# A four-layer graph network kernel: centred projections in the output stage, an earlier numerator in the message pass, and half of the factor fetch in the key count

## The chip, the cores and the metric

The kernel runs on one core of a Trainium2 chip. The metric is the device time of one execution in microseconds; the time before is the median of three runs.

## What is computed

Four layers over one graph, 50,000 nodes and 25,000 edges with 128 features, each added to its input behind a layer norm and a ReLU. Cut to what the change touches:

```python
h = max(layernorm(x), 0)
# layer 0: attention. agg is the weighted sum over the edges of a node
out = (agg + gat_bias) @ proj_w.T + proj_b
x = x + layernorm(out) * ln_gamma + ln_beta
h = max(layernorm(x), 0)
# layer 1: message pass. mish(x) = x * tanh(softplus(x))
e = mish(h[src] + edge_attr @ W_e_k + W_e_b)
agg = segment_sum(e, dst);  x = x + mlp((1 + eps) * h + agg)
h = max(layernorm(x), 0)
# layer 2: factor edges
msg = relu(concat(h[src], factors[dst]) @ Wm + bm)
agg = segment_sum(msg, src);  x = x + h + relu(concat(h, agg) @ Wc + bc)
h = max(layernorm(x), 0)
# layer 3: graph edges
agg = segment_sum(edge_weight * (h @ weight)[dst], src)
x = x + layernorm(elu(agg + bias)) * ln_gamma + ln_beta
```

## The kernel before, in words

The program is a row of stages, each a function with a block of its own: an instruction stream per engine, joined by semaphores. A stage ends when every engine has run out of its stream, and only then does the next begin. In order: prepare (weights are loaded and folded), count_keys (the tables by which the edges are sorted), attention_inputs, attention_edges, attention_outputs (the output stage), message_edges (the message pass), mlp, factor_edges, graph_edges. Nodes go in 98 blocks of 512 (four tiles of 128), edges in 49 groups of 512.

Within a stage, each engine runs pipelined(eng, stages, count, unroll). Step tau calls each listed function in the listed order, and a function with lag k works on block tau - k. The order in this list is the engine's order. done(eng, sem, g, before) makes the engine wait until block g - before has passed sem, so done(..., g) is a true dependence and done(..., g, 2) says that a double buffer is free again. A helper such as stats4 or normalise4 makes four instructions, one a tile.

prepare loads 34 arrays on SyncE's queue, one DMA each; VectorE then works in steps that each wait for the one before: sums of weights, and biases split into three bf16 parts (c0, bc and b3) which a matmul with ones adds into PSUM. The row lone is the last layer's result for a node without edges.

count_keys builds one-hot rows of the keys on VectorE and ScalarE (hots, square), counts them on TensorE, 49 steps, then copies hirow out of PSUM and signals kept, and last makes the pointer table jump. SyncE waits for kept, stores hirow twice, waits for jump and stores it.

Fetch brings the factor rows of the edges in order: two gathers of 128 rows by GpSimd into prows (four buffers), and a store to t_factors by SyncE. All of it lies in the output stage.

The output stage for a block: load the attention sum (ga, 256 KB), transpose it in four matmuls (psT), copy on ScalarE (gT), project in four matmuls onto a bias (psO), statistics on VectorE (first, aggregate1), root on ScalarE (deviation1), inverse and offset (scale, offset), normalise on ScalarE (y), gain and second on VectorE (times g0, plus xb), where xb is x (256 KB) plus be0, made on GpSimd (shift). Then the statistics of the sum (stats2, aggregate2, deviation2, finish, finish_offset) and a store of 260 KB. The fetch moves 2 x 128 KB beside it, 1028 KB a block in all.

The message pass: GpSimd gathers node rows, ScalarE normalises them (node), TensorE adds the edge's product (product, psZ), ScalarE makes the argument (zb) and the exponential (ex), VectorE the numerator (num), ScalarE the logarithm (ln) and inverse (den), VectorE the message and a running sum; TensorE transposes back (psB), ScalarE copies out (evacuate_act) and GpSimd scatters. Beside it, the edges' places by source are looked up: TensorE's lookups into psL, VectorE's picks from it, two tiles before and two behind the second call.

The factor edges: gathers on GpSimd, lone on GpSimd (two additions a group that make the output of every node as if it had no edge, od), the rest on VectorE, ScalarE and TensorE as before. SyncE stores od in store_dense before it comes to the stores of the step and the loads of the next.

## Time and profile before

| what | value |
|---|---|
| time before, median of 3 runs | 4667.67 us (4665.16 to 4667.76) |
| the profiled execution, its own time | 4676.38 us |
| its span, first to last instruction | 4674.5 us |
| granted TensorE clock, mean | 0.763 |
| TensorE busy | 3073.9 us, 66% |
| VectorE busy | 3438.1 us, 74% |
| ScalarE busy | 2262.1 us, 48% |
| GpSimd busy | 3064.1 us, 66% |
| moved | 635.90 MB, 136 GB/s |

PE is TensorE's matmuls and PEld its weight loads, DVE is VectorE, ACT ScalarE, POOL GpSimd and SPq SyncE's queue. Busy time leaves out waits, and the issue of DMAs on SyncE. A row of an engine may name, in brackets, how long it sat idle before and what ended that. PEclk and the clock are the TensorE clock that was granted, as a share of 2.4 GHz; its lower level is 1.2 GHz. No engine is busy for three quarters of the span, so the page alone names no bound; the stages do.

### The profile page before, as it was taken

Reading aid. Unit: us, or ns where it says so; the run is one execution under the profiler, and the core shown is the slowest. Engines: PE = TensorE matmul, PEld = TensorE weight load, DVE = VectorE, ACT = ScalarE, POOL = GpSimd, SP = SyncE. Lnnn points to the kernel's source line nnn. Section 1 sums busy time; section 2 is a strip of 40 time slices with the busy share of each in tenths; the row PEclk is TensorE's granted clock in tenths of the full one; section 3 lists DMA queues with packets and bytes.
Section 4 is the critical chain, followed back from the end, with each engine's and each line's share of the span. In section 5 each row is a group of like instructions: output and inputs, shape, how many; then the busy total and the mean of one; then the engine's idle time right before and its main releaser. Section 6 shows DMA issues by size and latency. Waiting matters only on the chain. (4 is left out here: it accounts for less than half of the span.)

```text
span 4674.5 us, 82854 instructions
## 1 busy us (share of the span) xinstructions
PE 3073.9 (66%) x16592; PEld 2380.2 (51%) x16592; DVE 3438.1 (74%) x12977; ACT 2262.1 (48%) x5302; POOL 3064.1 (66%) x2748
## 2 busy tenths in 40 slices
PE   4688855455555666646666759999999677743332
PEld 3477743222222444435555548888888455532231
DVE  6799967777776799955656548888887588855554
ACT  5777741111111455546656546666666343345444
POOL 0044447777776677736666657777776777667777
PEclk9899975555555665568888879999999788855555
DMA  2199963333332666632333224444443788732232
GB/s 26 45 307 308 306 211 95 85 91 94 95 95 61 198 215 217 216 92 63 73 72 76 68 87 150 155 152 152 153 151 127 199 235 234 211 71 68 65 68 57
DMA packets 779164, 635.90 MB, mean 136 GB/s; under 512 B 307584, under 2 KB 588415, under 8 KB 779060
## 3 DMA queue, kind: packets, MB, share of 16 engines
q1 hardware_dynamic: 703796, 499.13, 37.3%
q0 software_dynamic: 75264, 135.68, 11.0%
q8 instruction: 29, 0.48, 0.0%
q14 instruction: 75, 0.61, 0.0%
HBM read 356.51 MB, written 288.47 MB: 138 GB/s over the span
## 5 line engine op out<-in xcount | busy, mean ns | idle before, releaser
L1379 POOL DMA_INDIRECT F_got<-t_att,F_index x392 | 455.8, 1163 | 143.2 <-issue 118.3
L680 POOL DMA_INDIRECT t_by_dst<-A_prec,A_place x196 | 197.6, 1008 | 453.4 <-DVE A_prec L649 421.4
L1223 PE MATMUL C_psO<-k_w,C_r 128*128 128x128 f32 x3136 | 366.2, 275 | 0.0
L1223 PEld LDWEIGHTS C_psO<-k_w,C_r 128*128 128x128 f32 x3136 | 358.0, 192 | 0.0
L1388 POOL DMA_INDIRECT t_sum_dst<-F_rows,F_goal x196 | 212.6, 1085 | 194.1 <-ACT F_rows L1363 147.9
L711 POOL DMA_INDIRECT B_prows<-in_factors,B_pindex x196 | 220.3, 1124 | 132.4 <-DVE B_pindex L702 84.5
L1406 POOL DMA_INDIRECT G_got<-t_x,G_index x196 | 234.4, 1196 | 104.3 <-DVE G_index L1289 57.7
L1379 POOL DMA_INDIRECT J_got<-t_x,J_index x196 | 221.6, 1131 | 105.7 <-issue 56.8
L667 POOL DMA_INDIRECT C_prec<-t_ptr,C_pindex x196 | 230.2, 1174 | 81.9 <-issue 41.8
L1379 POOL DMA_INDIRECT F_got<-t_x,F_index x196 | 211.8, 1080 | 97.1 <-issue 58.2
L1422 PE MATMUL J_psK<-k_ident,J_rec 128*128 128x128 f32 x196 | 53.2, 427 | 296.9 <-ACT J_kr L1445 277.9
L1200 PE MATMUL C_psH<-C_hT,k_w1h 128*128 128x512 f32 x784 | 248.2, 398 | 0.0
L1388 POOL DMA_INDIRECT t_gat<-F_rows,F_goal x196 | 199.7, 1019 | 72.7 <-issue 58.6
L1388 POOL DMA_INDIRECT out_x<-J_rows,J_goal x196 | 206.6, 1054 | 59.8 <-issue 54.3
L2050 PE MATMUL F_psV<-k_ident,F_v 128*8 128x128 f32 x196 | 49.6, 407 | 295.2 <-DVE F_m L1972 255.5
L680 POOL DMA_INDIRECT t_by_src<-C_prec,C_place x196 | 199.9, 1020 | 46.3 <-issue 35.8
L579 PE MATMUL F_psL<-F_count,F_hot_t 128*128 128x256 f32 x784 | 216.9, 427 | 0.0
L1571 PE MATMUL F_psZ<-F_bT,k_we 128*128 128x512 f32 x98 | 69.0, 788 | 211.3 <-ACT F_bT L1531 211.3
L579 PE MATMUL A_psL<-A_count,A_hot_t 128*128 128x256 f32 x784 | 202.4, 381 | 0.0
L530 DVE SCALAR_TENSOR_TENSOR F_scr<-k_iota,k_key,F_psL 128x256 bf16<-128x256 f32 x196 | 90.4, 480 | 147.2 <-PE F_psL L579 142.9
L307 ACT ACTIVATE J_h<-J_got 128x128 f32<-128x128 f32 x196 | 80.7, 482 | 240.3 <-DMA J_got<-t_x,J_index 240.1
L1422 PEld LDWEIGHTS J_psK<-k_ident,J_rec 128*128 128x128 f32 x196 | 35.0, 217 | 313.4 <-issue 294.3
(318 smaller groups left out, 11200.5 us busy)
## 6 DMA issues: line engine op xcount, KB each, us to landing
t_att<-A_o SPq DMA_DIRECT2D x98, 288.0 KB
t_x<-B_xo SPq DMA_DIRECT2D x98, 260.0 KB, 2.1
C_x<-t_x SPq DMA_DIRECT2D x98, 260.0 KB, 2.7
t_x<-C_xo SPq DMA_DIRECT2D x98, 260.0 KB
t_x<-C_xp SPq DMA_DIRECT2D x98, 260.0 KB, 2.1
G_xd<-t_x SPq DMA_DIRECT2D x98, 260.0 KB, 4.5
A_x<-in_x SPq DMA_DIRECT2D x98, 256.0 KB
t_gat<-A_o SPq DMA_DIRECT2D x98, 256.0 KB
```

Source lines behind the costliest of these rows:

```text
L307: last = nc.scalar.activation(out[:, j, 0:D], src[:, j, 0:D], func, bias=shift(j), scale=scale(j))
L530: nc.vector.scalar_tensor_tensor(self.scr[:, m % 2, j, :], s["iota"][:, :], s["key"][:, k, 2, bass.ds(g * n + j, 1)], self.psL[:, j % 2, 0 ...
L579: last = nc.tensor.matmul(self.psL[:, j % 2, 0:LO], self.hot_t[:, b, half, j * P:(j + 1) * P], self.count[:, b, half, :], start=(half == 0 ...
L667: self.nc.gpsimd.indirect_dma_start(self.rec[:, m, j, 2:3], None, self.pointers, bass.IndirectOffsetOnAxis(ap=self.index[:, m, j:j + 1], a ...
L680: self.nc.gpsimd.indirect_dma_start(self.table, bass.IndirectOffsetOnAxis(ap=self.place[:, m, j:j + 1], axis=0), self.rec[:, m, j, :], Non ...
L711: self.nc.gpsimd.indirect_dma_start(self.rows[:, m, j, :], None, self.table, bass.IndirectOffsetOnAxis(ap=self.index[:, m, j:j + 1], axis= ...
L1200: last = nc.tensor.matmul(psH[:, k], w[left][:, k * P:(k + 1) * P], hT[:, b, right], start=(i == 0), stop=(i == 2))
L1223: last = nc.tensor.matmul(psO[:, j * P:(j + 1) * P], r[:, b, k, j * P:(j + 1) * P], w["w2"][:, k, :], start=(k == 0), stop=(k == 3))
L1379: nc.gpsimd.indirect_dma_start(self.got[k][:, m, j, :], None, x, bass.IndirectOffsetOnAxis(ap=self.index[:, m, k, j:j + 1], axis=0), bound ...
L1388: nc.gpsimd.indirect_dma_start(target, bass.IndirectOffsetOnAxis(ap=self.goal[:, m, j:j + 1], axis=0), self.rows[:, m, j, :], None, bounds ...
L1406: self.nc.gpsimd.indirect_dma_start(self.got[0][:, m, j, :], None, x, bass.IndirectOffsetOnAxis(ap=self.index[:, m, 0, j:j + 1], axis=0), ...
L1422: last = self.nc.tensor.transpose(self.psK[:, j * P:(j + 1) * P], self.rec[:, m, j, self.key:self.key + 1].to_broadcast([P, P]), self.iden ...
```

## The change

Five edits, in one go.

1. prepare is gone as a stage. Its loads, its arithmetic and its memsets move into count_keys. Seven loads go first (keys), the others behind them (loads); the count waits for keys alone, and the arithmetic stands behind the pointer work on VectorE.
2. Fetch takes one gather of 128 rows a step, reads its index from ints directly, and stores 64 KB a step. 98 steps stand in count_keys, SyncE's part behind its wait on kept and the stores of hirow, and ahead of the pointer store; 98 steps stay in the output stage. GpSimd's streams of both are unrolled (straight).
3. The output stage. The projection's weights and c0 have their mean over the outputs taken off in advance, so that psO has mean zero; squares with a sum on ScalarE give the variance. A second projection with weights and bias times g0 (projg, c0g) goes into psG, and one multiply-add a tile on VectorE makes psG * rs + xb. Statistics of psO, their aggregation, the offset, the normalisation, gain and second are gone. Lags are shorter.
4. In the message pass, numerator and weigh_argument move ahead of clip, flags and the second picks in VectorE's order.
5. In the factor edges, lone moves from GpSimd to VectorE, behind offset.

```diff
 def count_keys
+        keys = [(s["ints"][:, 0, :], a["src_col"]), (s["ints"][:, 1, :], a["dst_col"]), (s["iota"][:, :], a["iota"]), (w["ident"][:, :], a["ident"]),
+                (s["rec"][:, :, 2:4], a["rec_col"]), (s["iotap"][:, :], a["iotap"]), (s["tri"][:, :, :], a["tri"])]
+        loads = [(w["hmask"][:, :], a["hmask"]), (w["expand"][:, :], a["expand"]),
...
+        fe = Fetch(ph, w, s, a["factors"], t["factors"], 0, TILES - NBLK)
         @block.sync
+            for into, source in keys:
+                sp.dma_start(into, source).then_inc(keyed, 16)
+            for into, source in loads:
+                sp.dma_start(into, source).then_inc(loaded, 16)
             for table in (t["by_dst"], t["by_src"]):
                 sp.dma_start(table[EPAD:SROWS, 0:REC], a["sentinel"]).then_inc(cleared, 16)
             sp.wait_ge(kept, 1)
             for k, table in enumerate((t["hi_src"], t["hi_dst"])):
                 sp.dma_start(table.rearrange("o (h c p) -> c (o h) p", h=2, p=P), hirow[0:HALF, k]).then_inc(cleared, 16)
+            pipelined(sp, [(fe.store(sp), 0)], fe.count, 4)
+            fe.end(sp)
             sp.wait_ge(pointed, 6)
+        @block.gpsimd
+        def _(pool):
+            limit = pool.to_reg(NPAD - 1)
+            pool.wait_ge(keyed, 16 * len(keys))
+            straight([(fe.gather(pool, limit), 0)], fe.count)
+            fe.end_pool(pool)
         @block.vector
+            dve.wait_ge(keyed, 16 * len(keys))
             nc.vector.tensor_copy(s["iotab"][:, :], s["iota"][:, :])
...
             nc.vector.tensor_tensor(jump[:, :, :], jump[:, :, :], node[:, :, :], ALU.add).then_inc(pointed, 2)
+            dve.wait_ge(loaded, 16 * len(loads))
...
+            for name, gained in (("proj", "projg"), ("c0", "c0g")):
+                then(nc.vector.bn_stats(bst[:, :], w[name][:, :]))
+                then(nc.vector.bn_aggr(bmv[:, :], bst[:, :]))
+                then(nc.vector.tensor_scalar(w[name][:, :], w[name][:, :], bmv[:, 0:1], None, ALU.subtract))
+                then(nc.vector.tensor_tensor(w[gained][:, :], w[name][:, :], w["g0"][:, :], ALU.mult))
+            for name in ("c0", "c0g", "bc", "b3"):
...
 class Fetch, gather
             reused(pool, self.kept[m], q * 16)
             self.ph.apart(pool)
-            for j in range(PAIR):
-                self.nc.gpsimd.indirect_dma_start(self.rows[:, m, j, :], None, self.table,
-                                                  bass.IndirectOffsetOnAxis(ap=self.index[:, m, j:j + 1], axis=0),
-                                                  bounds_check=limit, oob_is_err=True).then_inc(self.fetched[m], 16)
+            self.nc.gpsimd.indirect_dma_start(self.rows[:, m, :], None, self.table,
+                                              bass.IndirectOffsetOnAxis(ap=self.s["ints"][:, 1, g + self.first:g + self.first + 1], axis=0),
+                                              bounds_check=limit, oob_is_err=True).then_inc(self.fetched[m], 16)
 def attention_outputs
-            pipelined(sp, [(load, 0), (load_x, 4), (fe.store(sp), 4), (store, 9)], NBLK, 4)
+            pipelined(sp, [(load, 0), (load_x, 2), (fe.store(sp), 3), (store, 7)], NBLK, 4)
...
-                done(pool, s_st2, g, 2)
+                done(pool, s_x1, g, 2)
                 nc.gpsimd.tensor_tensor(xb[:, b], x[:, m], ...)
-            pipelined(pool, [(fe.gather(pool, limit), 1), (shift, 6)], NBLK, 4)
+            straight([(fe.gather(pool, limit), 0), (shift, 4)], NBLK)
...
+            def combine(g, q, m):
+                done(dve, s_mmg, g)
+                done(dve, s_inv1, g)
+                done(dve, s_xb, g)
+                for j in range(SLOTS):
+                    last = nc.vector.scalar_tensor_tensor(xo[:, m, j, 0:D], psG[:, m, j], rs[:, b, j:j + 1], xb[:, b, j], ALU.mult, ALU.add)
+                last.then_inc(s_x1, 1)
...
-            pipelined(dve, [(scale, 5), (finish, 8), (offset, 5), (finish_offset, 8), (fe.indices(dve), 0), (second, 7), (gain, 6), (stats2, 7), (first, 3), (aggregate2, 7), (aggregate1, 3)], NBLK, 4)
+            pipelined(dve, [(scale, 4), (finish, 6), (combine, 5), (finish_offset, 6), (stats, 5), (aggregate, 5)], NBLK, 4)
...
+            def square(g, q, m):
+                for j in range(SLOTS):
+                    last = nc.scalar.activation(sq[:, b, j], psO[:, b, j], ACT.Square, accum_out=ss[:, b, j:j + 1])
+                last.then_inc(s_sq, 1)
...
-            pipelined(act, [(deviation2, 8), (evacuate, 1), (normalise, 5), (deviation1, 4)], NBLK, 4)
+            pipelined(act, [(deviation1, 4), (deviation2, 6), (evacuate, 1), (square, 3)], NBLK, 4)
...
+            def project_gained(g, q, m):
+                done(pe, s_x1, g, 4)
+                biased4(nc, psG[:, m], w["c0g_parts"], w["ones"])
+                for j in range(SLOTS):
+                    last = nc.tensor.matmul(psG[:, m, j], gT[:, b, j * P:(j + 1) * P], w["projg"][:, :], start=False, stop=(j == SLOTS - 1))
+                last.then_inc(s_mmg, 1)
-            pipelined(pe, [(project, 2), (turn, 0)], NBLK, 4)
+            pipelined(pe, [(project, 2), (project_gained, 2), (turn, 0)], NBLK, 4)
 def message_edges
-            pipelined(dve, [(ph.indices(dve), 0), (pl.picks(dve, (0, 1)), 3), (mish, 5), (scan, 5), (clip, 3), (ph.flags(dve, ph.s_scan), 3), (pl.picks(dve, (2, 3)), 3), (ph.goals(dve), 3), (numerator, 4), (weigh_argument, 4), (pl.keep(dve), 3), (pl.hots(dve), 1)], GROUPS, 4)
+            pipelined(dve, [(ph.indices(dve), 0), (pl.picks(dve, (0, 1)), 3), (mish, 5), (scan, 5), (numerator, 4), (weigh_argument, 4), (clip, 3), (ph.flags(dve, ph.s_scan), 3), (pl.picks(dve, (2, 3)), 3), (ph.goals(dve), 3), (pl.keep(dve), 3), (pl.hots(dve), 1)], GROUPS, 4)
 def factor_edges
-            pipelined(pool, [(ph.fetch(pool, t["x2"], [s_xh]), 0), (lone, 2)], GROUPS, 4)
+            pipelined(pool, [(ph.fetch(pool, t["x2"], [s_xh]), 0)], GROUPS, 4)
...
-                            (offset, 7), (stats, 6), (shift, 6), (aggregate, 6)], GROUPS, 4)
+                            (offset, 7), (lone, 2), (stats, 6), (shift, 6), (aggregate, 6)], GROUPS, 4)
```

## Rows read from the trace of the kernel before

**Rows 1.** Windows: us, busy PE, PEld, DVE, ACT, POOL, PEclk, DMA share, GB/s.
```profile
209.00:665.00 456.00, 370.31 (x2354) 319.31 (x2352) 426.33 (x2552) 341.27 (x785) 197.59 (x196) 0.97 0.95 290
...
1535.00:2040.00 505.00, 315.05 (x1280) 229.88 (x1280) 467.24 (x2263) 244.62 (x688) 347.77 (x297) 0.59 0.66 207
2040.00:2745.00 705.00, 459.13 (x2250) 371.96 (x2250) 403.20 (x1271) 406.54 (x784) 421.68 (x390) 0.84 0.30 67
```

**Rows 2.** Timeline, first two stages: start us, duration us, engine, work.
```profile
15.73 14.16 SPq L125 DMA_DIRECT2D k_iota<-in_iota  x1
...
33.55 0.23 DVE L135 TENSOR_SCALAR w_away<-k_b 128x128 f32<-128x128 f32 x1 [31.42 <-DMA k_tri<-in_tri]
...
48.77 0.29 DVE L175 TENSOR_TENSOR k_lone<-w_baru,k_be 128x128 f32<-128x128 f32 x1
...
50.82 0.23 DVE L347 CAST k_iotab<-k_iota 128x256 bf16<-128x256 f32 x1
...
190.85 0.38 SPq L339 DMA_DIRECT2D t_hi_src<-H_hirow  x1
...
204.31 0.40 SPq L341 DMA_DIRECT2D t_ptr<-H_jump  x1
...
208.25 2.05 PE L552 MATMUL A_psC<-k_start,k_ident 128*128 128x512 f32 x2 [9.40 <-PEq L79]
```

**Rows 3.** Timeline at the graph edges' start: the fourth gather and who needs it.
```profile
4114.73 1.01 POOL L1379 DMA_INDIRECT J_got<-t_x,J_index  x1 [0.30 <-issue]
...
4117.36 1.65 ACT L307 ACTIVATE J_h<-J_got 128x128 f32<-128x128 f32 x4 [10.49 <-DMA J_got<-t_x,J_index]
```

**Rows 4.** Landing of the store of factor rows, all 98, in the output stage.
```profile
DMA to landing us min/median/max: 2.6/3.1/4.6
```

**Rows 5.** Groups of the output stage by line: busy, mean ns, idle before.
```profile
L307 ACT ACTIVATE B_y<-B_psO,B_nm,B_rs 128x128 f32<-128x128 f32 x392 | 147.5, 457 | 81.9 <-DVE B_nm L917 81.9
...
L917 DVE SCALAR_TENSOR_TENSOR B_nm<-B_mv,B_rs 128x4 f32<-128x4 f32 x98 | 97.4, 994 | 0.1
...
L293 DVE BATCH_NORM_STATS2 B_st<-B_xo 128x6 f32<-128x128 f32 x392 | 84.4, 275 | 0.0
...
L300 DVE BATCH_NORM_AGGREGATE B_mv<-B_st 128x2 f32<-128x6 f32 x784 | 65.7, 153 | 2.2 <-DVE B_st L293 1.4 <-issue 0.3
...
L979 ACT ACTIVATE B_sd<-B_mv,k_eps 128x4 f32<-128x4 f32 x98 | 29.1, 297 | 152.6 <-DVE B_mv L300 152.6
```

**Rows 6.** Timeline of TensorE in the output stage, a slow and a fast block.
```profile
1701.10 0.58 PE L287 MATMUL B_psO<-k_c_parts,k_ones 3*128 3x512 bf16 x1 [1.46 <-ACT B_y L307]
...
1701.61 2.07 PE L996 MATMUL B_psO<-k_proj,B_gT 128*128 128x128 f32 x8
...
1705.92 0.37 PE L287 MATMUL B_psO<-k_c_parts,k_ones 3*128 3x512 bf16 x1 [1.38 <-ACT B_y L307]
...
1706.22 1.16 PE L996 MATMUL B_psO<-k_proj,B_gT 128*128 128x128 f32 x8
```

**Rows 7.** Message pass: the longest wait, 2100 to 2650 us, then a timeline.
```profile
ACT F_ln L1548 <- DVE F_num L1495: 219.9, 41, 6.2
...
2310.95 0.59 ACT L1531 ACTIVATE F_bT<-F_psE 128x512 f32<-128x512 f32 x1
...
2317.78 0.60 PE L1432 MATMUL F_psB<-k_ident,F_sums 128*128 128x128 f32 x4
...
2320.80 0.57 ACT L1363 ACTIVATE F_rows<-F_psB 128x512 f32<-128x512 f32 x1
...
2324.69 0.59 ACT L1531 ACTIVATE F_bT<-F_psE 128x512 f32<-128x512 f32 x1
```

**Rows 8.** Factor edges: two rows of the timeline, then 100 us by window.
```profile
3863.55 2.31 POOL L1637 TENSOR_TENSOR G_od<-G_xd,k_lone 128x512 f32<-128x512 f32 x2
3863.92 1.98 DVE L1289 CAST G_index<-G_rec 128x4 int32<-128x4 f32 x1 [1.50 <-DMA G_nxt<-t_by_src]
...
3800.00:3900.00 100.00, 73.51 (x364) 51.72 (x363) 81.89 (x187) 40.08 (x99) 79.20 (x68) 0.86 0.84 235
```

301 lines of the change are left out of this document (128 added, 173 removed).

## The prediction, made before the changed kernel ran

> **What bounds the kernel now.** I read the page first for the span, then the busy time by stage, then for each stage that the change touches its groups, its waits and a stretch of its timeline. The nine stages run one after the other, so each is a sum of its own. The rows by stage [rows 1] show three that matter: the attention inputs (209 to 665 us) with transfers at 0.95 of their time and a TensorE clock of 0.97, the output stage (1535 to 2040) with VectorE at 467 of 505 us, and the message pass (2040 to 2745) where TensorE, the busiest, has 459 of 705 us. Whoever sees 57 to 65% busy on every engine has a ring of waits to look for.
>
> The start [rows 2]: the loads are issued on SyncE, and behind the load of the 8-byte records (k_rec) the next issue takes 14.16 us. VectorE's weight arithmetic runs from 33.55, released by the last load, to 49.06. The count's first VectorE work behind its loads (k_iotab) stands at 50.82, the store of hirow at 190.85, the pointer store at 204.31, and the next stage's first matmul at 208.25.
>
> The output stage: TensorE's bias matmuls of one block and the next start at 1701.10 and 1705.92, a block each 4.82 us [rows 6], and VectorE works 467/98 = 4.8 us a block [rows 1]. It is the bound. In it, the offset of four numbers takes 994 ns on average [rows 5].
>
> The message pass: 41 waits in the 550 us asked for, so 13.41 us a group, and in each ScalarE stands 5.4 us (219.9 in all) for the numerator [rows 7].
>
> The factor edges: 68 GpSimd instructions in 100 us, six a group, are 8.8 us a group, with transfers at 0.84 [rows 8].
>
> **The factor fetch and the key count.** The new order of loads puts the key count's seven first: rec is the fifth. The 32nd load was issued at 15.73, so an issue is 0.48 us and rec leaves near 2.7 and takes 0.7. The same 14.2 us stall follows, to 17.6; VectorE was released 3.7 us after the stall's end (29.89 to 33.55), which gives 21.3, and k_iotab at 21.4 us in place of 50.8. Everything in the loop comes 29.4 us earlier: the hirow store at 161.5.
>
> But SyncE's program has the wait on kept before the loop of fe.store, and VectorE gives kept only behind the whole loop of hots. The gather has four buffers. So four gathers go out early and GpSimd then stands, from the fifth on, until SyncE's first store, at 161.5 + 2 x 0.42 = 162.3 us. Queued behind that waiting SyncE are all 98 stores, and behind the last of them the pointer store, which the stage's end needs. So the fetch does not lie in the count: 94 of 98 gathers come after it.
>
> What one costs: GpSimd issues a gather each 1.31 us (1.01 and 0.30 idle), and the fourth's rows are there 1.62 us after its issue ends (4117.36 less 4115.74) [rows 3]. The store of factor rows lands 2.6 to 4.6 us after issue, median 3.1, with 128 KB in a busy stage [rows 4]; here it is half the size on idle engines, so I take 2.6. A buffer's round is 1.01 + 1.62 + 0.1 + 2.6 + 0.1 = 5.43 us for four, 1.36 each. From the fifth at 162.3 + 2.6 + 0.1 = 165.0: 93 x 1.36 = 126.5, then 2.6 for the last gather and 2.7 for its store, 296.8; pointer store; and 3.94 us to the next stage as now (204.31 to 208.25): 300.7 against 208.25, **+93 us**. Bounds: 1.31 a gather gives +88; a store of 3.1 us, 1.48 a gather, gives +105.
>
> The weights' arithmetic (33.55 to 49.06, 15.5 us on VectorE before) and the added centring and c0g, some 20 more operations at about 0.26 us, come behind the pointers on VectorE, 175 to 196 us. The fetch covers them to 297; without that cover they cost 21 us. The loads of the weights lie under the count.
>
> **The output stage.** VectorE loses the first statistics (4), their aggregation, the offset with its 0.99 us, the gain, the second addition at 0.7 each and the index copy; it gains four multiply-adds of 128x128 from PSUM. Left: two reciprocals and an offset at 0.15 to 0.18 each; four multiply-adds, as four statistics of the same width take 84.4/98 = 0.86 us, 0.9; four statistics 0.86; four aggregations 0.34 (65.7/784 each) [rows 5]; one wait for ScalarE's root, 0.30 and two wake-ups: 2.9 us a block. ScalarE trades four normalisations (147.5/98 = 1.5 us) for four squares of the same shape with a sum. What the sum costs no row shows for ScalarE: nothing, or up to 0.2 each: the nearest rows of so short an operation are 153 ns for an aggregation on VectorE and 297 for a root of four numbers on ScalarE [rows 5]. With the evacuation (0.58, as its like in [rows 7]) and two roots (0.5) that is 2.6 to 3.4 us; I take 3.2. TensorE does the transposes and two projections. In the fast stretch a projection with its bias is 1.46 us (1705.92 to 1707.38), in the slow one 2.58 (1701.10 to 1703.68) [rows 6]; four transposes at full clock are 0.60 [rows 7]. So 3.5 us a block at 2.4 GHz and 6.4 at 1.2. GpSimd: one gather and one shift, 1.3 + 1.3, 2.6. Transfers: 0.66 x 5.15 = 3.4 us a block before for 1028 KB; 900 KB now, 3.0. TensorE at 3.5 is the highest; a stage that has it at 81% busy is granted 0.97 [rows 1], and at 90% here I expect the same. Real stages sit a little above their highest engine: 3.75 us. 97 x (4.82 - 3.75) = **-104 us**; bounds 3.4 (-138) and 4.82 (0).
>
> Of VectorE against GpSimd the factor edges show a row: GpSimd's addition starts at 3863.55, and VectorE's cast of four numbers, started at 3863.92, takes 1.98 us and ends with it [rows 8]. The offset in the output stage, 994 ns, has the same look, so finish_offset, of the same shape, may be held as well when the shift on GpSimd has started first, at about 1 us more a block. I let it go free: it is issued directly behind the last multiply-add, and the shift that could hold it waits for that one's end. [...]
>
> **The message pass.** Ahead of picks, the numerator needs only the exponential, which ScalarE has made 0.5 us after bT; the logarithm then need not wait. What is late next is the evacuation of psB, which waits for TensorE's transposes back. From bT's end (2311.54) to their end (2318.38) is 6.84 us; from there ScalarE does the evacuation, the inverse, the columns, the copy and bT: 2320.80 to 2325.28, 4.48 [rows 7]. With a wake-up 11.40 us a group against 13.41. GpSimd: 421.7/390 + 0.30 = 1.38 a DMA, eight a group, 11.05, just below. 48 x 2.01 = **-97 us**; bounds 11.05 (-113) and 12.5 (-44), if look-ups or picks come late.
>
> **The factor edges.** GpSimd loses 2.3 us of addition a group and the wait for the index behind it. VectorE gains 2 x 0.69 and loses the 1.8 us that the cast is held: 7.2 - 1.8 + 1.4 = 6.8 us. TensorE 6.5. Transfers 0.84 x 8.8 = 7.4, at 0.95 of the time 7.8. I take 8.2: 48 x 0.6 = **-29 us**; bounds 7.8 (-48) and 9.2 (+20), if the later addition on VectorE delays the stores that SyncE waits for.
>
> **Sum**: 93 - 104 - 97 - 29 = -137. The profiled execution took 4676.38 us about a span of 4674.5, 0.2% over the median 4667.67; the stages' differences carry over: 4667.67 - 137 = 4531 us.
>
> **Rivals.**
> 1. As forecast, 4490 to 4575: 0.48.
> 2. The output stage gets another bound near 4.2 us: the held offset (2.9 + 1.1 = 4.0 on VectorE) or costlier sums on ScalarE. For it: the 994 ns. Against: the order of issue above. -60 for -104: 4575. 0.17.
> 3. The message pass stops at 12.5 us on another wait: 4584. For it: its TensorE look-ups wait for picks that now come later on VectorE. Against: the picks of the second pair wait for TensorE's look-ups anyway, and the moved work fits ahead of these. 0.12.
> 4. Both stop short and the factor edges give 10: 93 - 60 - 44 - 10 = -21, 4647. 0.12.
> 5. The fetch does lie in the count (the change does what its name says): the stage ends at 196 us, 12 earlier than now, in place of 93 later: 4426. Against: SyncE's order. 0.05.
> 6. Slower: TensorE stays at 1.2 GHz in the output stage, now with the doubled projection on its path: 6.4 us a block, +153 for -104: 4788. It decides from 5.16 us a block (4.82 + 33/97) on. For it: the clock there is 0.59 now. Against: TensorE then waits for nothing, and the stage at 0.97 is 81% busy. 0.06. The Trainium skill, TensorE: Matmul & The Clock Gate, Part 4: PE-mode transpose, says that transposes do not bring the clock up. By that rule only the projections would count, most of TensorE's time here either way; the attention inputs, with transposes in their mix, had 0.97.
>
> A measurement of this kernel can tell about 0.2%, 9 us. Faster 0.89 (cases 1, 2, 3, 5 and 0.07 of 4), within 0.03, slower 0.08 (case 6 and the worst of 4). Range 4470 to 4625: it leaves out 5, 6 and three quarters of 4, 0.20.
>
> **What would show it.** Gathers of factor rows (prows) in the first stage: four before some 10 us into the count, the rest from 163 to 292 at about 1.36 us; the next stage's first matmul at 301. The output stage at 3.75 us a block with a clock over 0.9, and finish_offset near 0.16 us. In the message pass no wait of the logarithm for the numerator, a wait of the evacuation for psB in its place, 11.4 us a group. In the factor edges no cast of 2 us. Wrong if a gather of the first stage takes over 1.6 us, or if either of the two large stages keeps its present pace.

## The result and the profile after

The changed kernel takes 4409.84 us (median of four runs, 4407.5 to 4414.33) against 4666.41 for the kernel before on the same chip: a ratio of 0.9452, 95% interval 0.9436 to 0.9469. That is 257 us less, where 137 were forecast; the time lies below the range. The profiled span is 4405.8 us. Three of four terms are off, all in the same direction:

| stage, first to last | before | after | change | forecast |
|---|---|---|---|---|
| start to next stage's first matmul | 208.25 | 302.32 | +94 | +93 |
| output stage, first load to last offset | 488.4 | 334.8 | -154 | -104 |
| message pass, first to last exponential | 646.6 | 521.6 | -125 | -97 |
| factor edges, first to last sum of a group (`add`, into G_rows) | 418.1 | 343.8 | -74 | -29 |

They sum to -259. The spans differ by 269; the last 10 us lie in the other stages and between them, no part over about 5. The recorded expectations call the sum of a group in the factor edges its residual.

**The start.** The timeline of the changed kernel: SyncE's queue, then GpSimd, VectorE, SyncE, GpSimd, SyncE and TensorE, each in its own fence; they answer to [rows 2].

```profile
2.88 0.69 SPq L261 DMA_DIRECT2D k_rec<-in_rec_col  x1
3.61 13.94 SPq L261 DMA_DIRECT2D k_iotap<-in_iotap  x1
```

```profile
26.40 1.07 POOL L707 DMA_INDIRECT H_prows<-in_factors,k_ints  x1 [0.31 <-issue]
```

```profile
21.00 0.29 DVE L291 CAST k_iotab<-k_iota 128x256 bf16<-128x256 f32 x1 [18.62 <-DMA k_tri<-in_tri]
```

```profile
161.13 0.38 SPq L268 DMA_DIRECT2D t_hi_src<-H_hirow  x1
...
162.09 8.08 SPq L716 DMA_DIRECT2D t_factors<-H_prows  x7
```

```profile
164.52 1.01 POOL L707 DMA_INDIRECT H_prows<-in_factors,k_ints  x1 [137.06 <-DMA t_factors<-H_prows]
```

```profile
293.81 0.39 SPq L272 DMA_DIRECT2D t_ptr<-H_jump  x1
```

```profile
302.32 1.19 PE L558 MATMUL A_psC<-k_start,k_ident 128*128 128x512 f32 x1 [125.08 <-PEq L79]
```

Read it as a relay. The stall of 14 us behind k_rec's load is the old one, earlier; k_iotab stands at 21.00 (forecast 21.4). The fourth gather is issued at 26.40, and the fifth has [137.06 <-DMA t_factors] in front of it: it waits for its buffer, and the store that frees it leaves SyncE only at 162.09, behind the store of hirow. Then the gathers come each 1.34 us on average (the last starts at 288.7), the pointer store goes out at 293.81 behind the last factor store, and the next stage follows. The 125.08 us in front of that matmul are charged to TensorE's queue: idle time has to be followed to what is late, not read off.

**The stages by window** (busy PE, PEld, DVE, ACT, POOL, then clock, DMA share and GB/s), to be held against [rows 1]: the output stage and the message pass.

```profile
1625.00:1966.00 341.00, 322.20 (x2156) 248.27 (x2156) 270.60 (x1470) 214.69 (x1079) 225.86 (x196) 0.97 0.84 265
1975.00:2550.00 575.00, 415.85 (x2250) 327.14 (x2250) 394.76 (x1269) 412.94 (x784) 430.96 (x390) 0.92 0.35 82
```

**The output stage.** VectorE is down from 467 us to 270.60 and TensorE is the busiest, with 322.20 of 341 at a clock of 0.97 where it had 0.59. One block and the start of the next on TensorE's timeline:

```profile
1782.64 0.39 PE L185 MATMUL B_psO<-k_c_parts,k_ones 3*128 3x512 bf16 x1
1782.96 1.16 PE L974 MATMUL B_psO<-k_proj,B_gT 128*128 128x128 f32 x8
1784.05 0.39 PE L185 MATMUL B_psG<-k_c0g_parts,k_ones 3*128 3x512 bf16 x1
1784.37 1.16 PE L982 MATMUL B_psG<-k_projg,B_gT 128*128 128x128 f32 x8
1785.36 0.60 PE L179 MATMUL B_psT<-k_ident,B_ga 128*128 128x128 f32 x4
1785.89 0.38 PE L185 MATMUL B_psO<-k_c_parts,k_ones 3*128 3x512 bf16 x1
```

Bias, projection, bias, projection, transposes, and the next block's bias at 1785.89, 3.25 us behind this one's. No row has an idle time in brackets. The steps from start to start are 0.32, 1.09, 0.32, 0.99 and 0.53; the durations overlap the next start. The groups of 100 us of this stage (busy, mean ns, idle before):

```profile
L945 ACT ACTIVATE B_sq<-B_psO 128x128 f32<-128x128 f32 x124 | 32.4, 284 | 0.0
...
L945 ACT ACTIVATION_READ_ACCUMULATOR B_sq<-B_psO 128x1 f32 x124 | 26.9, 217 | 0.0
...
L928 DVE SCALAR_TENSOR_TENSOR B_xo<-B_mv,B_xo 128x4 f32<-128x4 f32 x31 | 4.9, 159 | 0.0
```

The squares' sums show as a read of 217 ns each, a row of its own. The last offset (L928) is 159 ns: in this stage it was not held.

**The message pass.** Groups of 2050 to 2450 us, 36 turns of the loop:

```profile
L1374 POOL DMA_INDIRECT t_sum_dst<-F_rows,F_goal x143 | 168.4, 1178 | 43.6 <-issue 41.8 <-DVE F_index L1275 1.8
...
L1534 ACT ACTIVATE F_ln<-F_num,k_two 128x512 f32<-128x512 f32 x36 | 26.1, 725 | 21.3 <-DVE F_num L1481 21.3
```

The logarithm (L1534) waits 21.3 us for the numerator in 36 groups, against 219.9 in 41 [rows 7]. GpSimd's idle time before the scatters is "issue" nearly throughout: the 0.30 us that each step between two of its transfers has. Its timeline, and VectorE's beside it:

```profile
2263.23 1.02 POOL L1374 DMA_INDIRECT t_sum_dst<-F_rows,F_goal  x1 [0.30 <-issue]
2264.55 1.60 POOL L1374 DMA_INDIRECT t_sum_dst<-F_rows,F_goal  x1 [0.30 <-issue]
...
2267.81 0.97 POOL L1374 DMA_INDIRECT t_sum_dst<-F_rows,F_goal  x1 [0.30 <-issue]
```

```profile
2264.06 1.28 DVE L1502 TENSOR_TENSOR_SCAN F_sums<-F_flag,F_sums,F_msg 128x512 f32<-128x512 f32 x1
```

One of the four scatters takes 1.60 us and the others 0.97 to 1.05. It is the one with most of VectorE's scan beside it. From 2150 to 2240 us there are eight such scatters, of 1.38 to 1.89 us, each with 0.7 us or more of a scan beside it; no other scatter there has more than 0.26.

The stage's average hides its pace. Where the loop is full, from the ninth exponential to the forty-fifth, a group takes 13.64 us before (2174.96 to 2666.12) and 11.33 after (2080.38 to 2488.45). At the two ends, where parts of the loop have not yet begun or have run out, it is less: the first seven groups fell from 95.5 to 69.4 us together and the last four from 46.4 to 34.3.

**The factor edges.** A window of 200 us and the index group from 100 us:

```profile
3550.00:3750.00 200.00, 156.07 (x882) 111.40 (x881) 184.66 (x511) 98.75 (x243) 132.95 (x108) 0.96 1.05 283
```

```profile
L1275 DVE CAST G_index<-G_rec 128x4 int32<-128x4 f32 x13 | 2.2, 166 | 6.1 <-DMA G_nxt<-t_by_src 6.0
```

The cast of the index is down from 1.98 us [rows 8] to 166 ns, the transfers' share is 1.05 at 283 GB/s where it was 0.84 at 235 [rows 8], and VectorE is busy 184.66 of 200 us. A group takes 343.8/48 = 7.16 us.

### The profile page after: what moved, and what is told of

Same layout as the page of the kernel before. It is cut to its first block and busy times, and to the rows that moved or that the text cites. A ratio compares the mean times of both kernels' runs of the same rounds, so it can differ in the third digit from the quotient of the medians.

```text
span 4405.8 us, 84033 instructions
## 1 busy us (share of the span) xinstructions
PE 2997.1 (68%) x17474; PEld 2329.5 (53%) x17474; DVE 3214.4 (73%) x12307; ACT 2240.0 (51%) x5694; POOL 2943.8 (67%) x2650
## 5 line engine op out<-in xcount | busy, mean ns | idle before, releaser
L1374 POOL DMA_INDIRECT t_sum_dst<-F_rows,F_goal x196 | 226.7, 1157 | 66.2 <-issue 57.1
L707 POOL DMA_INDIRECT H_prows<-in_factors,k_ints x98 | 100.0, 1020 | 189.3 <-DMA t_factors<-H_prows 138.8
L585 PE MATMUL F_psL<-F_count,F_hot_t 128*128 128x256 f32 x784 | 197.3, 396 | 4.5 <-DVE F_scr L536 2.3
L1430 ACT ACTIVATE F_kr<-F_kr 128x1 f32<-128x1 f32 x98 | 19.4, 198 | 354.5 <-PE F_psK L1408 354.5
L2064 PE MATMUL F_psB<-k_ident,F_sums 128*128 128x128 f32 x196 | 92.9, 474 | 146.0 <-DVE F_sums L1991 146.0
```

Of the source, the lines that this page charges most:

```text
L585: last = nc.tensor.matmul(self.psL[:, j % 2, 0:LO], self.hot_t[:, b, half, j * P:(j + 1) * P], self.count[:, b, half, :], start=(half == 0 ...
L707: self.nc.gpsimd.indirect_dma_start(self.rows[:, m, :], None, self.table, bass.IndirectOffsetOnAxis(ap=self.s["ints"][:, 1, g + self.first ...
L1374: nc.gpsimd.indirect_dma_start(target, bass.IndirectOffsetOnAxis(ap=self.goal[:, m, j:j + 1], axis=0), self.rows[:, m, j, :], None, bounds ...
L2064: nc.tensor.transpose(ph.psB[:, j * P:(j + 1) * P], ph.sums[:, m % 2, j * P:(j + 1) * P], w["ident"][:, :])
```

## The experiments

All times stand against the kernel before on the same chip. Since the medians move by 8 us between chips, I compare ratios: the changed kernel has 0.9452, and 0.001 is 4.7 us. Intervals reach 0.0017 to either side, so differences under about 10 us are read from the stage's own rows.

| run | median us | ratio | against the changed kernel |
|---|---|---|---|
| e1_store_behind_fetch | 4321.24 | 0.9246 | -96 |
| e2_message_old_order | 4550.03 | 0.9731 | +130 |
| e3_lone_on_gpsimd | 4496.6 | 0.9616 | +77 |
| e4_fetch_in_output_stage | 4373.29 | 0.9357 | -44 |
| e5_no_bias_psG | 4409.86 | 0.9436 | -7 |
| e6_message_dve_extra | 4431.0 | 0.9484 | +15 |
| e7_factor_operand_on_act | 4410.98 | 0.9441 | -5 |
| e8_store_and_operand | 4306.6 | 0.9214 | -111 |
| e9_all_fetch_in_count | 4411.13 | 0.9446 | -3 |
| e10_all_in_count_no_bias | 4410.39 | 0.9444 | -4 |
| e11b_bias_twice | 4436.87 | 0.9502 | +23 |
| e12_fewer_bytes_factor_edges | 4386.89 | 0.9394 | -27 |
| e13_message_pool_extra | 4414.82 | 0.9452 | 0 |
| e14_old_output_stage | 4541.49 | 0.9727 | +128 |
| e15_three_scatters | 4364.34 | 0.9353 | -46 |
| e16_fewer_bytes_copy_on_vector | 4388.13 | 0.9400 | -24 |

### The key count: does the fetch cost 94 us because of SyncE's order?

```
-            sp.wait_ge(kept, 1)
-            for k, table in enumerate((t["hi_src"], t["hi_dst"])): ...
             pipelined(sp, [(fe.store(sp), 0)], fe.count, 4)
             fe.end(sp)
+            sp.wait_ge(kept, 1)
+            for k, table in enumerate((t["hi_src"], t["hi_dst"])): ...
```

> SyncE's wait for the record and its store of the rows are moved behind the loop that stores the fetched factors; nothing else changes. In the changed kernel the fifth gather waits until 137.06 us for a factor store, because SyncE issues those stores only from 162.09 us, behind that store of the rows at 161.13; the stage then ends at 302.32. Theory (the fetch does not lie in the key count, it stands behind it, on SyncE's order): the stores go out from about 35 us, all 98 gathers end in the shade of the key count, the stage ends at about 200 to 208 us, and the kernel takes about 4310 to 4320 us, some 94 less than the changed kernel's 4410. Rival (the key count's VectorE work holds up GpSimd's descriptors, or the transfers, so the fetch is slow wherever it lies): a gather takes 2 us or more in the count, and half of the gain or more is missing: 4350 or above.

The gathers of factor rows in this run (count, min/median/max ns, first and last start):

```profile
L707 POOL DMA_INDIRECT H_prows<-in_factors,k_ints x98: 1004/1056/1450, 21.8 to 161.5; - x98
```

All 98 gathers end in the shade of the count, at a median of 1.06 us for 1.01 in the open, and the next stage's first matmul is at 197.7 instead of 302.3. The kernel gains 96 us. So the 94 us are SyncE's program order, and the rival that VectorE's work slows the fetch has fallen. What ends last in the stage is now VectorE's weight arithmetic, at 194.7. In this run the factor edges took 356.0 us for 343.8, which takes 12 of the stage's 105 back; I come to that below.

> No factor is fetched in the key count; all 196 gathers, two a block, and stores of twice the size lie in the output stage, whose arithmetic stays the changed one. Theory (GpSimd bounds then): the key count gives back about 94 us, and the output stage's block goes from 3.25 to 2 x 1.31 + 1.3 = 3.9 us, + 0.65 x 98 = + 64: about 4380 us, 30 below the changed kernel. Rival (TensorE covers the second gather too): 4315. Rival (the stores and gathers slow the transfers, 0.84 busy already): a block of 4.3 us or more, 4420 or above, not below the changed kernel.

The edit takes the Fetch of the first stage out and gives the one of the output stage two gathers a block, as in the kernel before. First to last transpose of the output stage are 365.9 us for 317.0: 3.77 us a block for 3.27, near the 3.9 of the theory. The start ends at 196.7. Sum: -106 + 49, and + 12 for factor edges of 356 us again: -45; measured -44. So with the new arithmetic the second half of the fetch costs 49 us in the output stage, 94 where the change puts it, and nothing in the count with SyncE in the right order.

One row of this run matters for the prediction's rival 2. The last offset of a block, in 200 us of the stage:

```profile
L919 DVE SCALAR_TENSOR_TENSOR B_xo<-B_mv,B_xo 128x4 f32<-128x4 f32 x52 | 42.6, 819 | 0.0
```

It has 819 ns where the changed kernel has 159. In the timeline one runs from 1704.18 to 1705.06 us and GpSimd's addition beside it from 1703.75 to 1705.03: with two gathers a block the addition has started before the offset is due. So both GpSimd, which issues without a pause beyond its steps, and VectorE's longer ring could set the 3.77; the run does not part them.

### The output stage: how much is arithmetic, and what bounds it now?

> The output stage's arithmetic is that of the kernel before (one projection, two layer norms on VectorE with the sums held by GpSimd's adds), but its GpSimd issues one factor gather a block as in the changed kernel; all else is the changed kernel. The stage's first transpose to last offset took 488.4 us before and 334.8 after. Theory A (all of the 154 us is the arithmetic): 4410 + 154 = 4564. Theory B (the halved fetch carries a part, since GpSimd's second gather and VectorE's held operations fed each other): 20 to 60 us of it comes with the fetch, 4505 to 4545.

The edit is the old body of the stage with `straight([(fe.gather(pool, limit), 1), (shift, 6)], NBLK)` and without fe.indices, VectorE's copy of the index. Its window of 200 us, and the groups of the gather and of the held offset:

```profile
1700.00:1900.00 200.00, 134.43 (x568) 99.58 (x568) 196.58 (x966) 107.93 (x307) 118.09 (x88) 0.63 0.63 202
```

```profile
L707 POOL DMA_INDIRECT B_prows<-in_factors,k_ints x44 | 63.8, 1450 | 6.8 <-issue 6.1
...
L913 DVE SCALAR_TENSOR_TENSOR B_nm<-B_mv,B_rs 128x4 f32<-128x4 f32 x44 | 39.9, 908 | 0.0
```

Theory B holds. From the first transpose to the last offset the stage took 485.8 us before, 460.0 here and 332.4 after: in this order 26 us came with the halved fetch, and the copy of the index that goes with it (before, GpSimd's gathers wait for that copy 40.7 us in 200), and 128 with the arithmetic. The split depends on the order: e4, with the new arithmetic and the whole fetch, takes 386.0, so 100 us are the arithmetic's and 54 the fetch's. VectorE is at 196.58 of 200, and a gather is issued in 1450 ns on average where it is 1031 beside the new arithmetic; the offset has 908 ns here (994 in [rows 5]) with no idle time in front of it. I read this as GpSimd's and VectorE's instructions lengthening each other; for the gathers no run isolates it.

The edit of e5 leaves the bias matmul of the second projection out:

```
-                biased4(nc, psG[:, m], w["c0g_parts"], w["ones"])
...
-                    ... w["projg"][:, :], start=False, stop=(j == SLOTS - 1))
+                    ... w["projg"][:, :], start=True, stop=True)
```

> The output stage's one bias matmul a block, into the gamma projection's bank, is left out and each of the four matmuls starts its own sum; the constant row is thus missing from the values times gamma. In the changed kernel TensorE shows 100.00 us busy of 100 there, and a block every 3.25 us, of which this matmul and its place take about 0.32. Theory (TensorE bounds the stage): 0.32 x 98 = 31 us less, some 4379 us, until VectorE's 2.7 to 2.8 us a block is reached. Rival (the transfers, 0.84 busy, or VectorE's chain set the pace, and TensorE's rows are only full because its ends are modelled): no change, 4410 within 5.

> All 196 gathers of factors lie in the key count, with the store of the rows behind their stores; the output stage keeps its arithmetic and has no fetch. In the run with the store moved, 98 gathers of 1.31 to 1.43 us ended at 161.5 us and the key count at 197.7; 196 of them end at about 22 + 196 x 1.43 = 302, so the stage again takes about what it does in the changed kernel, and this run tells of the output stage. Theory A (TensorE, 100.00 us busy of 100, sets its 3.25 us a block and the transfers do not): unchanged within 6 us, 317 us from the first to the last transpose. Theory B (the transfers do, 0.90 busy at 284 GB/s both here and without the bias matmul; the fetch is 128 KB of about 920 KB a block): 10 to 30 us shorter.

> As the run with all gathers in the key count, and the gamma projection's bias matmul is left out too (its constant row is missing from the values times gamma). Without it, but with the fetch, the stage shrank only from 317 to 311 us where TensorE's work fell by 31. If the transfers were what then held it: without the fetch's 128 KB a block it comes down to TensorE's 2.9 us or VectorE's 2.8, 285 us from the first to the last transpose. If it was a ring of waits (squares, deviation, combine) and not the transfers: 305 to 311 again.

> The output stage's bias matmul of the gamma projection is issued twice a block, as a group of its own the first time, and the second writes over it, so TensorE gets 0.32 to 0.38 us more a block. Theory (TensorE stands at its limit in the changed kernel; the ring of waits that took over without this matmul lies only 0.07 us below): 31 to 37 us more, 4441 to 4447 by the changed kernel's 4410. Rival (something beside TensorE holds the stage and TensorE has room): 10 us or less.

The same 200 us in five kernels: the changed one, e5 (without the bias matmul), e9 (without the fetch in this stage), e10 (without both), e11b (bias twice).

```profile
1700.00:1900.00 200.00, 200.00 (x1356) 154.37 (x1357) 170.44 (x926) 134.13 (x675) 143.06 (x125) 1.00 0.90 284
```

```profile
1700.00:1900.00 200.00, 177.69 (x1298) 145.41 (x1296) 166.40 (x929) 130.14 (x680) 142.80 (x124) 1.00 0.92 285
```

```profile
1700.00:1900.00 200.00, 200.00 (x1356) 154.48 (x1357) 169.70 (x925) 133.81 (x682) 78.61 (x62) 1.00 0.70 243
```

```profile
1700.00:1900.00 200.00, 176.99 (x1297) 145.12 (x1295) 166.39 (x926) 130.72 (x682) 77.76 (x62) 1.00 0.71 244
```

```profile
1700.00:1900.00 200.00, 200.00 (x1331) 145.69 (x1329) 159.17 (x867) 121.78 (x637) 132.69 (x116) 1.00 0.86 266
```

From the first to the last transpose the stage takes 317.0, 310.9, 317.0, 310.4 and 338.7 us. One more bias matmul costs 21.7 us, 0.22 a block (the second starts 0.22 us behind the first, where I had taken 0.32 or more): TensorE, with 200.00 of 200, is the bound. One less gives 6.1 and not 31: something stands 0.06 to 0.07 us below TensorE. It isn't the transfers: without the fetch their share falls from 0.92 to 0.71, and the stage stays at 310.4. My theory A of e9 held, and its theory B and the transfers of e10 fell. What e10 waits for, on ScalarE's timeline and VectorE's:

```profile
1797.92 0.27 ACT L941 ACTIVATE B_sq<-B_psO 128x128 f32<-128x128 f32 x1
...
1798.17 0.28 ACT L941 ACTIVATE B_sq<-B_psO 128x128 f32<-128x128 f32 x1
...
1800.38 0.30 ACT L954 ACTIVATE B_sd<-B_mv,k_eps 128x4 f32<-128x4 f32 x1 [1.00 <-DVE B_mv L198]
...
1803.63 0.30 ACT L954 ACTIVATE B_sd<-B_mv,k_eps 128x4 f32<-128x4 f32 x1 [1.03 <-DVE B_mv L198]
```

```profile
1800.71 0.18 DVE L919 RECIPROCAL B_xo<-B_sd 128x4 f32<-128x4 f32 x1 [0.30 <-ACT B_sd L954]
1800.91 1.13 DVE L900 SCALAR_TENSOR_TENSOR B_xo<-B_psG,B_rs,B_xb 128x128 f32<-128x128 f32 x4
```

ScalarE's second root waits for VectorE's aggregation, VectorE's reciprocal (1800.71) for that root, and its multiply-adds (1800.91) stand behind the reciprocal in its order: the ring of a block on VectorE with one trip to ScalarE, 1803.63 less 1800.38 = 3.25 here, 310.4/97 = 3.20 on average. The prediction had 2.9 us for it. Of the 0.3 missing, the multiply-adds take 0.14 (1.04 us from their start to the next row's, 1801.95, for 0.9), and the aggregation waits 0.19 for its own statistics. That this ring is what holds e10 is read from the timeline; no run shortened it. Two squares start 0.25 us apart (1797.92, 1798.17), each with its read: that is all that square and sum cost.

### The message pass: the order, and what comes next

The edit of e2, in VectorE's order:

```
-(numerator, 4), (weigh_argument, 4), (clip, 3), (ph.flags(dve, ph.s_scan), 3), (pl.picks(dve, (2, 3)), 3), (ph.goals(dve), 3)
+(clip, 3), (ph.flags(dve, ph.s_scan), 3), (pl.picks(dve, (2, 3)), 3), (ph.goals(dve), 3), (numerator, 4), (weigh_argument, 4)
```

> In the message pass the numerators and the weights' arguments are put back behind the picks, as in the kernel before; all else is the changed kernel. The traces have the stage's first to last group at 646.6 us before and 521.6 after. Theory (the order alone made the whole 125 us): about 4410 + 125 = 4535 us. Rival, the size forecast for this part: + 97, 4507. Rival (part of the gain comes from the output stage ahead of it, which leaves the engines in another state, or from the clock): + 60 or less, 4470.

> In the message pass VectorE makes one more product a group, the size of the numerators, into a tile that nobody reads. Theory (GpSimd is the bound: it waits only 0.3 us a group for other engines, and issues eight transfers of about 1.4 us in 11.2): nothing changes, 4410 within 6. Rival (a ring through VectorE's picks, indices and the fetch sets the group's 11.2 us): 0.69 x 49 = 34 us more, 4444.

> In the message pass GpSimd adds two 128x128 tiles once a group, into a tile that nobody reads: by the 1.275 us of its 128x512 add, about 0.35 us and the step to the next instruction. Theory (GpSimd's eight transfers, back to back at about 1.4 us each, are the bound): 0.35 to 0.7 us a group more, 17 to 34 us in 49 groups. Rival (the ring through VectorE and the scatters' landing sets the group and GpSimd fills its time with stretched instructions): under 5 us.

> In the message pass the fourth of each group's four scatters is not sent, so a quarter of the sums stays zero, and GpSimd issues seven transfers a group in place of eight. The run with one more GpSimd add cost nothing, though the trace shows GpSimd's eight issues back to back, 0.3 us apart, at 11.2 us a group; one of the scatters is 0.5 us longer than the others each time, beside VectorE's scan, and in that run it was shorter. Theory A (GpSimd's issues are the bound, and the stretch beside the scan is contention): 1.3 us a group less, about 9.9, 50 to 64 us in 49 groups, 4350 to 4360. Theory B (the ring from the scatters' landing through VectorE's goal, the next load and VectorE's index sets 11.2, and the long scatter is where GpSimd's slack shows): less than 15 us.

The exponentials' group (first and last start) with the old order, with VectorE's extra product, with GpSimd's extra add and with seven transfers:

```profile
L1529 ACT ACTIVATE F_ex<-F_zc x49: 617/627/630, 2005.1 to 2651.5; 128x512 f32<-128x512 f32 x49
```

```profile
L1530 ACT ACTIVATE F_ex<-F_zc x49: 620/627/631, 2002.9 to 2539.2; 128x512 f32<-128x512 f32 x49
```

```profile
L1534 ACT ACTIVATE F_ex<-F_zc x49: 617/627/629, 2003.5 to 2525.5; 128x512 f32<-128x512 f32 x49
```

```profile
L1531 ACT ACTIVATE F_ex<-F_zc x49: 618/628/631, 2001.1 to 2481.2; 128x512 f32<-128x512 f32 x49
```

The old order takes 646.4 us, what the kernel before took (646.6): the whole 125 us are the order's (the kernel's +130 includes slower factor edges, below). For the bound the runs first spoke against each other. VectorE's product costs 14.7 us where "GpSimd alone" allowed none and the ring 34, and GpSimd's own add costs 0.4 where "GpSimd" asked for 17. Seven transfers in place of eight decide: 480.1 us, 41.5 less (theory A asked for 50 to 64, B for less than 15, so the size fits neither, but A is the nearer by far). GpSimd is the bound. In the full loop a group takes 10.27 us in place of 11.33, 0.2 short of the 1.27 that a scatter and its step take; the first seven and the last four groups gain 1.7 and 1.3 us together. So something else comes next; in the timeline of e15 the first scatter of some groups waits for the evacuation:

```profile
2271.04 1.02 POOL L1375 DMA_INDIRECT t_sum_dst<-F_rows,F_goal  x1 [1.16 <-ACT F_rows L1350]
```

The two odd results are in the scatters' durations. GpSimd in e6, whose product adds a long operation on VectorE, and in e13, with its own add behind the scatters:

```profile
2170.48 1.39 POOL L1374 DMA_INDIRECT t_sum_dst<-F_rows,F_goal  x1 [0.30 <-issue]
```

```profile
2266.32 1.27 POOL L1374 DMA_INDIRECT t_sum_dst<-F_rows,F_goal  x1 [0.30 <-issue]
...
2270.49 0.97 POOL L1374 DMA_INDIRECT t_sum_dst<-F_rows,F_goal  x1 [0.30 <-issue]
2271.47 0.47 POOL L1457 TENSOR_TENSOR F_idle<-k_g,k_be 128x128 f32<-128x128 f32 x1
```

In e6 a second scatter of each group is long, 1.39 us, besides the one beside the scan: 0.36 us a group, and the stage's 14.7 us are 0.31. In e13 the long one takes 1.27 in place of 1.6 and the step behind the last is 0.3 shorter, which together pay for the add's 0.47 and its step. An engine whose instructions stretch beside another's is no fixed sum. That these stretches come from VectorE's work alongside is read from the coincidence, not shown by a run of its own.

### The factor edges: VectorE, or the transfers?

> The factor edges' mask of the lone rows goes back from VectorE to GpSimd; all else is the changed kernel. That stage's first to last group took 418.1 us before and 343.8 after. Theory (the place of this one operation made the whole 74 us): about 4410 + 74 = 4484 us, with the cast of the index back at about 1.5 us mean. Rival, the size forecast for this part: + 29, 4439. Rival (the stage also gained from what the ordering of the other operations changed): + 30 to 50.

The cast of the index in this run, from 100 us:

```profile
L1275 DVE CAST G_index<-G_rec 128x4 int32<-128x4 f32 x12 | 22.9, 1906 | 16.8 <-DMA G_nxt<-t_by_src 16.8
```

e3 takes 418.0 us from first to last sum, as the kernel before (418.1): the whole 74 us are that one operation's place, and the cast is back at 1906 ns. How much of the 74 is the hold and how much the 2.3 us of additions in GpSimd's own order, no run parts.

The edit of e7, the copy of the operand on ScalarE:

```
-                nc.vector.tensor_copy(bT[:, m % 2], psE[:, :]).then_inc(s_bT, 1)
+                nc.scalar.activation(bT[:, m % 2], psE[:, :], ACT.Copy).then_inc(s_bT, 1)
```

> In the factor edges the copy of the transposed operand goes from VectorE (busy 184.66 us of 200 in the changed kernel) to ScalarE (98.75 of 200). Theory (VectorE now bounds this stage at 7.16 us a group): up to 0.65 x 49 = 32 us less, 4378 to 4395. Rival (the transfers bound it, whose share is 1.05 there): no change, 4410 within 5. Second rival (the copy sits in ScalarE's order behind a longer wait and holds TensorE): slower.

The edit of e12 and e16, one store of lone rows a group in place of two:

```
-                for u in range(PAIR):
-                    sp.dma_start(blocks4(out, g * PAIR * BLK + u * BLK), od[:, m, u]).then_inc(finished[m], 16)
+                sp.dma_start(blocks4(out, g * PAIR * BLK), od[:, m, 0]).then_inc(finished[m], 16)
```

> In the factor edges the operand's copy is on ScalarE, and of each group's two stores of lone rows (256 KB each) only the first is made, so that part of the output is not written. A group moves about 283 GB/s x 7.16 us = 2.03 MB in the changed kernel, so this is an eighth less. Theory (the transfers bound this stage, which the copy's move alone left at 343.5 us from first to last against 343.8): 43 us less at 7.16 x 0.87 = 6.3 us a group, 300 us; VectorE's 169.89 of 200 would still allow 6.1. Rival (a ring through the gather of indices and rows sets 7.16): no change, 340 or more.

> In the factor edges only the first of each group's two stores of lone rows is made, as in the run with fewer bytes, but the operand's copy stays on VectorE. With both edits the stage went from 343.8 us to 322.6 from its first residual to its last; with the copy's move alone it stayed. Theory A (VectorE, 92 per cent busy, and the transfers, share 1.05, both stand near the limit): fewer bytes alone give 3 to 12 us. Theory B (the transfers alone bound it): the whole 21 us again. Theory C (VectorE alone): nothing.

The same 200 us with the copy on ScalarE (e7), fewer bytes besides (e12) and fewer bytes alone (e16):

```profile
3550.00:3750.00 200.00, 155.75 (x884) 110.25 (x883) 169.89 (x484) 110.03 (x267) 119.27 (x108) 0.96 1.07 282
```

```profile
3550.00:3750.00 200.00, 160.22 (x948) 113.49 (x948) 183.25 (x519) 119.26 (x289) 131.04 (x117) 0.99 1.04 270
```

```profile
3550.00:3750.00 200.00, 160.69 (x952) 113.94 (x949) 196.05 (x551) 104.32 (x260) 142.68 (x116) 0.99 1.01 268
```

Moving 15 us of 200 off VectorE leaves the stage at 343.5: VectorE, though 92% busy, is not the bound. An eighth fewer bytes gives 322.1 alone and 322.6 with the copy moved: the number of theory B of e16. It is 21 us and not the 43 that the bytes alone would give; in e16 VectorE is at 196.05 of 200, so it comes next; what holds e12 at the same pace, with VectorE at 183.25, I can't say.

A rival to the transfers is left. Who leaves a store out leaves out its bytes and also its issue on SyncE, and 21 us are 0.44 us a group, about one issue and its step. SyncE waits for other engines in only 5.2 of 200 us of the changed kernel, and in 37.8 of e16. The issue of the edge rows' load, in the changed kernel and in e16 (count, min/median/max ns, first and last start):

```profile
L1590 SPq DMA_DIRECT2D G_got<-t_by_src x49: 373/973/2026, 3442.9 to 3788.6; - x49
```

```profile
L1590 SPq DMA_DIRECT2D G_got<-t_by_src x49: 372/436/1715, 3447.8 to 3771.5; - x49
```

The same issue has 373 ns at the median in the kernel before, where the transfers' share is 0.84 [rows 8]. That it stretches to 973 at a share of 1.05 speaks for transfers that hold SyncE up, but that the stage is bound by the transfers and not by SyncE's issues is argued, not shown.

Open as well: with the same code in this stage the factor edges take 344 to 348 us in nine kernels and 355 to 356 in e1, e2 and e4. In e1 the transfers there have the same share, 1.05, at 274 GB/s for 283, and the issue of that load has 1299 ns at the median. The record shows one thing that the three share: they were measured on one chip, and the eight others whose chip is on record, on four other chips. So it may be that chip and not their code; the same kernel was not profiled on both.

### Both edits together

> Both the store of the rows behind the fetch's stores, and the operand's copy on ScalarE. The first alone took 97 us off the changed kernel by the ratios. Theory (they lie in different stages and add): 0.9246 of the kernel before for the first, and the second's gain on top, 4290 to 4310 us. Rival (the second gives nothing): 4315 to 4321.

0.9214 of the kernel before, 95% interval 0.9198 to 0.9229, and 0.9246 for e1 alone (0.9231 to 0.9262). The factor edges take 346.3 us here and 356.0 in e1, but e1 ran on the chip of the slow three and e8 on another, where e5 and e6, without the copy's move, have 347.6 and 347.7. So about 10 of these 15 us are that slow case gone and not the copy's move, and that e8 beats e1 is not shown. The sure part is SyncE's order.

## Why the prediction was right or wrong

**The key count and the fetch: right in mechanism and size.** Four gathers early, the rest from 164.52 (forecast 165.0) at 1.34 us (1.36), pointer store at 293.81 (296.8), +94 for +93. The reason for the pace was another: the stores landed in 1.5 us at the median, where I took 2.6, so GpSimd's own step sets it and not a buffer's round. That the sum fits within 2 us is partly luck: the pointer store was 3 us early, and 8.5 us passed from it to the matmul, where the forecast had 3.94. e1 gives the counterproof. Rival 5, the fetch hidden in the count, is what e1 does.

**The output stage: the failed step is "TensorE at 3.5 is the highest ... Real stages sit a little above their highest engine: 3.75 us".** The engine was right (e11b) and so was the clock (1.00 in the middle of the stage), which rules rival 6 out, but 3.5 added whole durations of rows whose next row starts earlier: 1.46 for a projection with its bias is 1.41 from start to start, and the transposes' 0.60 is 0.53. Their sum by steps is 3.25. Then 0.25 was added for waits, and the stage has none. By pieces: the pace after is 3.27 for 3.75 (-47), the pace before was 4.67 on average and not the 4.82 of one pair of blocks (+15), and the end of the stage, from the last transpose to the last offset, shrank from 33.2 to 15.4 us (-18), which had no term. -104 - 47 + 15 - 18 = -154. Rival 2's held offset didn't come here, 159 ns, but it is real: in e4, with GpSimd busier, it has 819. The sums on ScalarE, taken at 0.2 each, cost less: squares with reads start 0.25 us apart.

On the hold itself: in e3, with GpSimd's additions back, the cast of the index has 1906 ns again, and without them 166. The Trainium skill, SBUF — State Buffer, section Who interferes with whom, lists the cast among the VectorE operations that can take both ports and so meet GpSimd; by that the trace agrees.

**The message pass: right mechanism, failed step "What is late next is the evacuation of psB ... 11.40 us".** The evacuation hardly waits (2.3 us in 36 groups): from bT's end to the end of the transposes back are 5.6 us in the changed kernel (2261.42 to 2267.03) where the chain took the old loop's 6.84. What is late next is GpSimd, which the prediction had "just below" at 11.05; with the stretched scatter its full loop takes 11.33. So the number 11.40 was nearly met, by luck. What made -97 too small stands elsewhere: "41 waits in the 550 us asked for, so 13.41 us a group" takes a count of waits for a count of groups, and the full loop before is 13.64; and 48 turns were all priced as full ones. 48 x (13.64 - 11.33) = 111, and the other 14 us come at the two ends.

**The factor edges: the failed step is "Transfers 0.84 x 8.8 = 7.4, at 0.95 of the time 7.8. I take 8.2".** The first half held: the cast's hold is gone and VectorE's other work fits. The 0.95 was the highest share that another stage shows [rows 1], taken as a limit, and the 0.4 us on top of 7.8 had no row; here the share is 1.05, so 7.4/1.05 = 7.0, and 7.16 was measured. 48 x (8.71 - 7.16) = 74 for 29.

**The rivals.** 3, 4 and 6 fell by their stages' rows. What had no case was that all three gains come in larger than forecast: every one of my rivals except 5 cut a gain or turned it, so the range ended 60 us above the result. Even all the best bounds at once, 88 - 138 - 113 - 48 = -211, stop short of the 257 measured.

## What to carry to other kernels

Work out an engine's load from the distance between starts of the rows, not from their durations, and don't add waits to the engine that bounds: here the output stage ran at that sum. Read a loop's pace from the starts of one row in its full part, and price the turns at its ends by themselves. A load put into another stage is hidden only if every queue that it shares is free of an earlier wait: here 98 stores of 0.33 us stood behind one wait on SyncE, and swapping two blocks of code was worth 96 us. Where one edit removes a stall on every engine's path, give the range a case in which all gains come in whole. Before two variants are compared by 10 us of one stage, measure them on one chip.

## What the runs showed of the hardware

- The issue of a load behind a transfer of 8-byte records takes 13.94 us (14.16 before) where its neighbours take 0.43, whether the transfer stands fifth in the row of loads or thirty-first.
- An indirect transfer's issue on GpSimd, 0.97 to 1.05 us alone, took 1.38 to 1.89 in the eight scatters beside VectorE's scan, and 1450 ns on average where VectorE is 98% busy with the old arithmetic. Two additions of 512 columns on GpSimd, 2.31 us together, held a cast of four numbers on VectorE for 1.9 us.
- ScalarE's accumulating square costs no more than 0.25 us from start to start, though it shows two rows of 284 and 217 ns.
- TensorE with no idle time at all was granted 1.00, the level of 2.4 GHz, with transposes in its mix; so it was in e5 and e10, busy 177 of 200 us with a wait of some 0.3 us in every block. The old arithmetic, busy 134 of 200 with waits of 1.2 to 1.5 us, had 0.63 (e14) and 0.59 (before), between the two levels. The Trainium skill, TensorE: Matmul & The Clock Gate, Part 4: PE-mode transpose, says transposes do not bring the clock up; with projections beside them nothing was lost here.
- The share of the DMA engines can pass 1: 1.05 to 1.07 in the factor edges, at 274 to 283 GB/s. Beside it the issue of a load on SyncE has 973 ns at the median, for 373 at a share of 0.84.
